# A fused MoE / conditioning / attention / MoE kernel: GpSimd's list of steps in an attention round is reordered, with a wait of its own for each transfer

## The diff under test

POOL_ROUND gets another order: three of the four table entries come to its beginning, right behind the rotary sums, the fourth stays at its end, and the eight gathers move between and behind them. GOT_PACE goes. In its place each gather waits for an event of its own: the first for an attention output of the round, the seventh for a combine step, five for a row maximum, the fifth for nothing further. The second to fourth table entries get such waits as well: for the round's first row maximum, for the split of the turned queries, and for the next round's first rotary product. The number of transfers, their sizes and all other engines' lists stay as they are.

```diff
     POOL_ROUND = (
-        ("qk", 1, 0), ("qk", 1, 1), ("got", 3, 0, 0), ("got", 3, 0, 1), ("got", 3, 0, 2), ("entry", -3, 0), ("base", -2),
-        ("got", 3, 0, 3), ("got", 3, 1, 0), ("norm", -1, 1), ("got", 3, 1, 1), ("norm", 2, 0), ("entry", -3, 1),
-        ("got", 3, 1, 2), ("entry", -3, 2), ("got", 3, 1, 3), ("entry", -3, 3))
+        ("qk", 1, 0), ("qk", 1, 1), ("entry", -3, 0), ("entry", -3, 1), ("entry", -3, 2), ("got", 3, 0, 0),
+        ("got", 3, 0, 1), ("got", 3, 0, 2), ("base", -2), ("got", 3, 0, 3), ("norm", -1, 1), ("got", 3, 1, 0),
+        ("norm", 2, 0), ("got", 3, 1, 1), ("got", 3, 1, 2), ("got", 3, 1, 3), ("entry", -3, 3))
-    GOT_PACE = (0, 3, 4, 6, 7, 7, 9, 10)
...
+    def wait_got_turn(e, b, n):
+
+        if n == 0 and b >= 4:
+            e.wait_ge(s_at, TB * (b - 4) + 1)
+        elif n == 6:
+            e.wait_ge(s_comb, TB * K0 * b + 2)
+        elif n in (1, 2, 3, 5, 7):
+            e.wait_ge(s_smax, 3 * NG * (b - 3) + {1: 5, 2: 6, 3: 7, 5: 9, 7: 10}[n])
+
+    def wait_entry_turn(e, b, n):
+
+        if n == 1 and b + 3 < B:
+            e.wait_ge(s_smax, 3 * NG * (b + 3) + 1)
+        elif n == 2 and b + 4 < B:
+            e.wait_ge(s_qk_lo, 2 * (b + 4) + 1)
+        elif n == 3 and b + 5 < B:
+            e.wait_ge(s_rot, 2 * TB * (b + 5) + 1)
...
                 if b >= 3:
-                    e.wait_ge(s_smax, 3 * NG * (b - 3) + GOT_PACE[t * K0 + k])
+                    wait_got_turn(e, b, t * K0 + k)
                 e.indirect_dma_start(
...
                     e.wait_ge(r1.s_slots, g + 1)
                     e.wait_ge(r1.s_weighted, g + 1)
+                wait_entry_turn(e, b, d[0])
                 e.indirect_dma_start(
```

## What the kernel has to compute

```python
x = x + L0_ffn(L0_cond(x))          # pooled attention, then 32 experts (top 4 of them, capacity 640)
c = einsum('bti,bio->bto', x, W[cat_ids]) + b[cat_ids]     # a matrix for each sequence
h = layernorm(c)                    # per sequence from here on
q, k, v = split(h @ Wqkv)           # 16 heads of 16; rotary on q and k
attn = softmax(causal(q k^T / 4)) v @ Wproj
r = c + attn
h2 = layernorm(r)
gates = softmax(h2 @ Wgate)         # 8 experts, top 2, capacity from the count of tokens
x = x + r + sum over the two chosen experts (gelu(h2 W1 + b1) W2 + b2) * gate
```

## The kernel as it stood

| what | value |
|---|---|
| median of 3 runs | 1528.45 us (1522.48 to 1532.55) |
| span of the profiled execution | 1528.6 us |
| PE busy | 1400.2 us (92%) |
| DVE busy | 1063.3 us (70%) |
| ACT busy | 898.7 us (59%) |
| POOL busy | 651.6 us (43%), 624 instructions |
| chain that ended last | PE 72%, DVE 9%, issue 6%, DMA 6% |
| TensorE clock, 713 to 1023 us | 1.00 |

### Its profile

How to read it: one execution, slowest core, us unless ns; L and a number is a source line. 1 busy time by engine, 2 the same in 40 slices (tenths; PEclk the granted TensorE clock), 3 DMA queues, 4 the chain that set the end, 5 groups by cost and what they waited for, 6 DMA issues and landing times.

```text
span 1528.6 us, 26383 instructions
## 1 busy us (share of the span) xinstructions
PE 1400.2 (92%) x9265; PEld 1191.2 (78%) x9265; DVE 1063.3 (70%) x2514; ACT 898.7 (59%) x2092; POOL 651.6 (43%) x624
## 2 busy tenths in 40 slices
PE   7987799999999997789999999999729999999997
PEld 5765799999999996558777677677618888888886
DVE  2998577777777775667887888886435666666654
ACT  5775345555555552258887887888616465465452
POOL 0222344434444313454556656654344445345333
PEclk9997999999999998899999999999759999999999
DMA  6421256666655633547667677566423343234212
GB/s 175 140 79 37 65 152 177 175 176 184 170 168 169 181 94 106 100 83 125 139 127 139 111 122 142 110 116 96 107 74 92 86 107 71 56 102 96 43 22 28
DMA packets 134323, 173.53 MB, mean 114 GB/s; under 512 B 21461, under 2 KB 106272, under 8 KB 134192
## 3 DMA queue, kind: packets, MB, share of 16 engines
q1 hardware_dynamic: 106032, 119.89, 30.9%
q0 software_dynamic: 28160, 51.96, 17.8%
HBM read 107.28 MB, written 42.08 MB: 98 GB/s over the span
## 4 chain that ended last, share of the span: by engine, by line
PE 72%; DVE 9%; issue 6%; DMA 6%; ACT 2%; POOL 2%; another core or an unknown queue 2%; SPq 1%; POOLq 0%; DVEq 0%; ACTq 0%
PE banks L929 33%; PE banks L1949 8%; PE banks L1437 5%; PE banks L1480 4%; PE banks L1951 4%; DMA xe<-pooled,idx 4%; PE banks L1533 3%; PE banks L991 2%; PE banks L451 2%; PE banks L1493 2%; PE banks L1454 2%; PE banks L1495 1%; PE banks L1925 1%; PE banks L1547 1%
## 5 line engine op out<-in xcount | busy, mean ns | idle before, releaser
L929 PE MATMUL banks<-hi_x,hi_w 128*128 128x320 f32 (+1 forms) x832 | 290.8, 349 | 18.0 <-issue 10.5
L929 PE MATMUL banks<-lo_x,hi_w 128*128 128x320 f32 (+1 forms) x832 | 288.3, 347 | 0.0
L929 PE MATMUL banks<-hi_x,lo_w 128*128 128x320 f32 (+1 forms) x832 | 288.0, 346 | 0.0
L870 POOL DMA_INDIRECT xe<-pooled,idx x160 | 159.7, 998 | 234.2 <-DVE hidden L964 104.0
L1584 ACT ACTIVATE PN<-banks,smax 128x256 f32<-128x256 f32 (+1 forms) x512 | 180.5, 442 | 12.8 <-DVE smax L1690 12.8
L929 PEld LDWEIGHTS banks<-hi_x,hi_w 128*128 128x128 f32 x832 | 159.8, 192 | 33.8 <-issue 17.7
L1949 PE MATMUL banks<-down_w,hi_h 128*128 128x512 f32 x512 | 184.4, 402 | 0.0
L1410 POOL DMA_INDIRECT got<-done,slot x128 | 125.5, 981 | 134.5 <-DVE smax L1690 70.1
L1910 POOL DMA_INDIRECT out<-X,tab x64 | 100.1, 1565 | 187.0 <-DVE X L2014 173.4
L929 PEld LDWEIGHTS banks<-hi_x,lo_w 128*128 128x128 f32 x832 | 159.7, 192 | 13.9
L929 PEld LDWEIGHTS banks<-lo_x,hi_w 128*128 128x128 f32 x832 | 160.1, 192 | 12.6 <-issue 0.2
(11 more groups left out here) (194 smaller groups left out, 3299.4 us busy)
## 6 DMA issues: line engine op xcount, KB each, us to landing
w<-in_L_ffn_w SPq DMA_DIRECT2D x96, 256.0 KB
done<-res SPq DMA_DIRECT2D x32, 640.0 KB
BIG<-in_L_ffn_W SPq DMA_DIRECT2D x16, 1024.0 KB
QS<-parts_qk SPq DMA_DIRECT2D x96, 128.0 KB
KS<-parts_qk SPq DMA_DIRECT2D x96, 128.0 KB
mask<-in_c_masks SPq DMA_DIRECT2D x16, 257.0 KB, 2.9
pooled<-XF SPq DMA_DIRECT2D x16, 256.0 KB, 3.2
WS<-in_L_cond_W SPq DMA_DIRECT2D x16, 256.0 KB
```

The costliest lines, as they stand in the source:

```text
L870: e.indirect_dma_start(xe[:, n % NXE, i, :], None, pooled, bass.IndirectOffsetOnAxis(ap=idx0[:, n * NS0 + i:n * NS0 + i + 1], axis=0)).the ...
L929: last = e.matmul(o, a[i], b[j], start=start and k == 0, stop=stop and k == 2, skip_group_check=True)
```

## Measured

New time over old: 1.0065, so slower.

The changed kernel takes 1540.04 us (median of 8 runs, 1533.71 to 1545.21) against 1529.21 us for the kernel before beside it: ratio 1.0065, 95% interval 1.0048 to 1.0083. It is 0.65% slower. The profiled execution has a span of 1540.6 us (before: 1528.6).

A forecast was written before the change was run, and what follows sets the result against it. TensorE was taken to bound the attention rounds. Eight late rounds give 16 us and up to three more up to 6; three quarters of 22 is 16, so 1528.45 - 16 = 1512.5 us, range 1502 to 1527 in 8 of 10 cases.

The forecast's parts named there:

- the run of three transfers: GpSimd's entry, gather, entry, 893.80 to 897.50 us, make ScalarE late with hT; TensorE stands 11.9 us in eight rounds.
- 2.0 us a late round: Attention rounds with table entries: each can fall from about 28.7 to 26.7 us; eight such rounds give 16 us.
- three quarters of 22 us: Eight late rounds give 16 us, up to three more behind 1023 us up to 6; discounted to 16 us.
- that the gathers could be moved for nothing: GpSimd's list: gathers wait for later events, such as a combine step or row maximum; transfers and bytes stay the same.
- slack: The other table entries go where ScalarE's and TensorE's work has slack; no separate size was given.
- The way to a loss that was named: Gathers and last entry hold GpSimd's in-order list; power or rotary sum 1 us late in 12 rounds, old wait stays: 1540 us.

## Review

### Why the prediction was wrong

**The forecast was 1512.5 us, a gain of 16 us; the kernel lost 10.8 us (1529.2 to 1540.0).** The range of 1502 to 1527 us did not hold the result.

**What was right: the run of three transfers.** The prediction said that GpSimd's entry, gather and entry, 1.3 us apart, delay ScalarE's copies ahead of hT, and with them TensorE's query and key products. In the changed kernel that wait is gone: TensorE's idle time before these products went from 11.9 us in eight rounds to 0.0. With only two table entries moved, so that no run in the rounds was longer than two, and every gather left as it was, the kernel took 1517.2 us against 1528.4, a gain of 0.81% (interval 0.64 to 0.97%). Even there the prediction's size was generous: it counted 2.0 us a late round, three quarters of 22 us in all, where the wait it meant to remove was 1.5 us a round. The two-entry version got 1.0 us a late round (222.2 us for eight instead of 230.0) and 11 us in all, with 4.7 us of the wait left.

**The step that failed: that the gathers could be moved for nothing.** The prediction looked at where each transfer was removed from, and of where the others went it said that there was slack. It never set the time at which a gather's data lands against the combine, VectorE's step that reads it. The trace of the kernel before has the two times: the fourth gather of a sequence was issued at 887.55 us and the combine began at 895.58, 8.0 us later, while the landing took a median of 7.0 us. About one microsecond was free. The change sent the first gather 4 to 6 us behind the value products instead of 2 us ahead of them, and the fourth 1 to 4 us later than before.

**Main cause of the loss.** All of the first four gathers now go out in the stretch in which the 12 copies that stack the queries and keys fill the DMA engines; before, two of them went out ahead of it in the round read. They land at 17 to 21 us in the round instead of 13 to 16, and VectorE's combine waits 28.0 us for them in 15 waits, where it waited 3.3. What stands behind the combine comes late too: TensorE's waits for ScalarE's exponentials grew from 4.0 to 16.5 us. The plainest sign is in the four rounds ahead of the table entries, where there was no wait for hT to remove and, but for one entry at their end, the gathers are the only transfers that moved: they take 117.7 us instead of 107.3, which is 10.4 of the 16.4 us that the attention rounds lose. With the gathers' old waits put back in the new order, and so the gathers earlier, these four rounds take 110.8 us (the residual add and the two powers also stand elsewhere in the new list, and what that costs is not shown). This table sets the runs side by side; halved copies leave half of each head's channels out of the scores:

```
                                           combine's wait     kernel us
                                           for gathers, us    (before beside it)
changed kernel                             28.0               1540.0 (1529.2)
changed, first gather ahead of entries     17.8               1531.9 (1530.2)
changed, each stack copy halved             8.3               1523.0 (1530.2), one run
kernel before, each stack copy halved      none listed        1529.5 (1528.4), one run
```

With the copies halved, the changed kernel gains 17 us and the kernel before gains nothing, so the smaller copies give back what the new places of the gathers cost. That is not the combine's wait alone: ScalarE also stood 9.3 us in 4 waits behind three gathers in a row, with no releaser on this core, and these waits went with the halved copies as well. How the 17 us divide between the two is not shown. The Trainium skill, page "DMA: Bandwidth & Descriptors", section "SWDGE vs HWDGE vs iDMA", says that transfers started by different engines run on the same 16 DMA engines and interleave there. The trace agrees: the copies are SyncE's and the gathers GpSimd's, and with the copies halved the fourth gather's median from issue to landing fell from 8.8 to 6.7 us in the changed kernel, and from 7.0 to 5.0 in the kernel before. With the first gather sent ahead, so that three stand beside full copies, it was 7.05 us. With four there but on their old waits it was 7.2 (eight rounds from 795 us on), so the number of gathers alone does not set it.

**A second cost, that the change moved and did not remove.** It is runs of transfers that GpSimd starts 1.3 us apart, behind which the engines that wait for TensorE stand still. The new waits are for events that are sometimes already past when GpSimd arrives at them, and then they hold nothing apart. One round of the changed kernel, GpSimd's, ScalarE's and TensorE's timeline:

```profile
926.46 0.97 POOL L1445 DMA_INDIRECT table<-pair,slot  x1 [0.31 <-issue]
...
927.74 0.99 POOL L1425 DMA_INDIRECT got<-done,slot  x1 [0.30 <-issue]
...
929.03 0.97 POOL L1425 DMA_INDIRECT got<-done,slot  x1 [0.30 <-issue]
...
930.31 0.95 POOL L1425 DMA_INDIRECT got<-done,slot  x1 [0.30 <-issue]
...
932.75 0.60 ACT L1647 ACTIVATE atT<-banks 128x512 f32<-128x512 f32 x1 [4.38 <-remote]
...
933.49 1.32 PE L1453 MATMUL banks<-wproj,atT 128*128 128x256 f32 x5 [3.94 <-ACT atT L1647]
```

Here GpSimd had itself come late (4.15 us idle before the entry at 925.18), and all five transfers from 925.18 to 931.26 went out in one run. ScalarE waited 4.38 us, TensorE 3.94, and the round took 34.0 us. Nor was it enough to give the gathers their old waits back in the new order: the combine's waits fell to 2.1 us, but three gathers stood packed behind the third entry, the eight rounds with entries took 244.8 us instead of 237.2, and the kernel took 1539.8 us.

**The way to a loss that was named.** The prediction named one: gathers tied to later events hold up GpSimd's list, so that a power or rotary sum comes 1 us late in each round, and the old wait stays, for 1540 us. That is the time that came, but not by that mechanism. The old wait went, and GpSimd's rotary sum held TensorE only 5.2 us in 5 waits. That the number agrees is chance. The mechanism itself exists in another order of the steps: with the gathers' new waits in the old order, VectorE waited 18.8 us in 13 waits for GpSimd's power, TensorE 16.7 us for VectorE behind it, and the kernel took 1567.7 us.

**Where the sum stands.** The changed kernel enters the thirteen rounds compared 1.2 us later (687.33 against 686.14 us) and needs 381.7 us for them instead of 365.3, 16.4 more, though its last one, without gathers, is faster (26.85 against 28.00 us). Behind them 5.6 us come back (471.6 us to the end instead of 477.2), which makes the 12.0 us between the profiled spans. Most of the 5.6 us stand in the trace when GpSimd issues the last table entry, for which layer 1 waits: 75.2 us behind the last value products instead of 79.4. All four kernels that have three entries at the list's beginning take 467 to 472 us behind the last value products, the three in the old order 476 to 477. So the earlier entries do pay, about 5 us, at a place that the prediction did not count.

### What to carry to other kernels

Before a transfer is moved on its queue, set two numbers beside each other: from its issue to its landing in the stretch where it will now run, and from its issue to its first reader. The duration of the issuing instruction (0.97 us here) says nothing of the first; the landing took from 2.5 us, where the DMA engines were busy for half of the time, to 10 us, where they were full. And a wait put in to space transfers out must be for an event that can't have passed already, or the queue sends them in one burst just when it is late.

### What the runs showed of the hardware

The profile's bar for an indirect transfer ends long before its data is there. The Trainium skill, page "Perfetto Trace Analysis", section "DMA Instruction — SWDGE (GPSIMD)", says that this end marks the last descriptor written and not the data moved. The trace agrees: in the changed kernel the bars of the 128 gathers take 0.94 to 1.39 us, and data lands up to 10.1 us behind the issue.

Indirect transfers that follow each other on GpSimd at 1.3 us go with late records of TensorE's semaphores, and breaking the run of three took most of the wait behind it away. Below, a run is a row of indirect transfers with starts at most 1.45 us apart, between 700 and 1045 us; the number is the largest time from the modelled end of a TensorE instruction to its semaphore's record within the run, as the median over the runs of that length:

```
                               one          two          three       four        five
kernel before                  0.01 (x47)   0.01 (x25)   2.2 (x8)    -           3.3 (x1)
before, copies halved          0.01 (x47)   0.01 (x26)   2.8 (x9)    -           -
two entries moved              0.01 (x38)   0.1 (x45)    -           -           -
new waits, old order           0.01 (x30)   0.01 (x12)   0.5 (x3)    1.3 (x14)   -
changed kernel                 0.01 (x94)   0.8 (x2)     1.3 (x8)    -           4.4 (x1)
changed, copies halved         0.01 (x91)   0.9 (x1)     0.6 (x9)    -           4.5 (x1)
old waits, new order           0.01 (x70)   1.4 (x11)    -           3.1 (x7)    4.7 (x1)
first gather ahead of entries  0.01 (x77)   0.01 (x10)   1.8 (x3)    1.6 (x5)    -
```

Within most kernels longer runs have the larger delays, but length alone does not set them: runs of four have 1.3 us in one kernel and 3.1 in another. ScalarE's and VectorE's work on products of that time stands still, with a releaser that the profile calls remote. Ends of matmuls are modelled, so whether TensorE itself stops or only its semaphores come late is not shown, nor is why.

TensorE's clock adds to the loss. In the kernel before the mean granted clock is 1.00 from 661 to 1071 us. In the changed kernel it is at half, 1.2 of 2.4 GHz, in two stretches (the third number from the end is the granted clock):

```profile
770.90:777.70 6.80, 6.46 (x35) 4.86 (x38) 5.71 (x11) 3.66 (x11) 2.32 (x3) 0.50 0.00 0
934.80:938.20 3.40, 3.40 (x11) 2.46 (x10) 2.15 (x6) 2.50 (x8) 0.00 (x0) 0.50 1.06 171
```

Just ahead of them TensorE had stood 1.43 us (until 769.82) and 3.94 us (until 933.49). The two stretches lie in the rounds of 33.6 and 34.0 us, where TensorE's busy time is 30.24 and 28.97 us instead of about 27. So in the round of 33.6 us, 7 longer than before, about half of the loss is work at the lower clock. For both stretches together that makes about 5 us, an estimate from half of 10.2 us.
